# One gather of forty in a two-layer graph network is fetched row by row by SyncE and ScalarE

**Profiler page.** How to read it: one execution, slowest core, us unless ns; L and a number is a source line. 1 busy time by engine, 2 the same in 40 slices (tenths; PEclk the granted TensorE clock), 3 DMA queues, 4 the chain that set the end, 5 groups by cost and what they waited for, 6 DMA issues and landing times.

```text
span 3997.0 us, 49797 instructions
## 1 busy us (share of the span) xinstructions
PE 2052.9 (51%) x10314; PEld 1830.2 (46%) x10315; DVE 1485.7 (37%) x5462; ACT 338.4 (8%) x1214; POOL 2981.1 (75%) x3153
## 2 busy tenths in 40 slices
PE   1655556565666666656644444444444444444444
PEld 1655555555565555555633333333333333333433
DVE  7433334343444444444533333333333333333333
ACT  4211111111111111111100000000000000000000
POOL 6777777777777777777757777777777777777776
PEclk9777877777777777787755555555555555555555
DMA  6333333333333333333312222222222222222222
GB/s 180 90 80 80 80 80 85 80 85 80 85 85 85 85 85 85 85 85 85 87 44 53 53 53 53 58 53 58 53 57 58 53 57 58 58 57 57 62 58 55
DMA packets 304049, 287.54 MB, mean 72 GB/s; under 512 B 159596, under 2 KB 250536, under 8 KB 303796
## 3 DMA queue, kind: packets, MB, share of 16 engines
q0 software_dynamic: 100096, 205.00, 19.5%
q1 hardware_dynamic: 177362, 65.95, 6.9%
q10 hardware_dynamic: 26338, 14.43, 1.2%
HBM read 265.90 MB, written 19.25 MB: 71 GB/s over the span
## 4 chain that ended last, share of the span: by engine, by line
POOL 64%; issue 23%; PE 6%; DVE 3%; DMA 3%; POOLq 1%; ACT 0%; DVEq 0%; SPq 0%; ACTq 0%
POOL ring L395 64%; PE bank L918 2%; PE bank L922 2%; DMA ring<-h_table,idx 2%; DMA xs<-in_x 1%; PE bank L954 1%; POOLq L259 0%; PE bank L957 0%; PE bank L958 0%; DVE agg L730 0%; DVE xs L830 0%; DVE SS L650 0%; POOLq L393 0%; PE bank L964 0%; DVE stage L688 0%
## 5 line engine op out<-in xcount | busy, mean ns | idle before, releaser
L918 PE MATMUL bank<-SS,ring 128*128 128x128 f32 x6256 | 1381.0, 391 | 1754.1 <-DMA ring<-g_table,idx 1079.8
L918 PEld LDWEIGHTS bank<-SS,ring 128*128 128x128 f32 x6256 | 1199.0, 286 | 1952.7 <-issue 1598.4
L395 POOL DMA_INDIRECT ring<-g_table,idx x1564 | 1476.3, 944 | 502.3 <-issue 476.0
L395 POOL DMA_INDIRECT ring<-h_table,idx x1524 | 1439.4, 944 | 484.8 <-issue 452.3
L730 DVE TENSOR_TENSOR agg<-agg,bank 128x128 f32 (+1 forms) x1173 | 300.9, 284 | 2194.9 <-PE bank L918 1244.7
L922 PE MATMUL bank<-SS,es 128*66 128x128 f32 x3128 | 557.8, 339 | 0.0
L722 DVE TENSOR_SCALAR SS<-bank,dst_tab,w_tab 128x128 f32<-128x128 f32 x1564 | 531.9, 402 | 27.0 <-issue 16.2
L922 PEld LDWEIGHTS bank<-SS,es 128*66 128x66 f32 x3128 | 501.7, 183 | 0.0
L720 DVE TENSOR_SCALAR SS<-bank,dst_tab 128x128 f32<-128x128 f32 x1564 | 436.4, 339 | 151.5 <-issue 105.5
L495 ACT ACTIVATE es<-ef 128x256 f32<-128x256 f32 x390 | 162.7, 417 | 1381.0 <-DVE agg L730 1318.5
L534 ACT ACTIVATE stage<-agg 128x128 f32 x98 | 21.1, 295 | 1941.3 <-DVE agg L730 1941.3
(11 more groups left out here) (112 smaller groups left out, 513.8 us busy)
## 6 DMA issues: line engine op xcount, KB each, us to landing
ef<-in_edge_attr SPq DMA_DIRECT2D x390, 128.0 KB
ring<-g_table,idx POOLq DMA_INDIRECT x1564, 2.5
ring<-h_table,idx POOLq DMA_INDIRECT x1524
g_table<-gbuf ACTq DMA_DIRECT2D x14, 448.0 KB, 3.1
out_x<-xs ACTq DMA_DIRECT2D x13, 448.0 KB
h_table<-agg SPq DMA_DIRECT2D x2, 1792.0 KB, 8.2
idx<-in_src SPq DMA_DIRECT2D x156, 10.0 KB, 2.0
h_table<-agg SPq DMA_DIRECT2D x1, 1344.0 KB, 6.5
```

The costliest lines, as they stand in the source:

```text
L395: pool.indirect_dma_start(ring[0:rows, u, k * D:(k + 1) * D], None, table[:, :], bass.IndirectOffsetOnAxis(ap=idx[0:rows, u, k:k + 1], axi ...
L918: last = mm(ps[:, 0:P], ring[0:rows, slot, k * D:(k + 1) * D], tiles[0:rows, k, :], start=(k == 0), stop=(k == K - 1))
```

**Starting point.**

| what | value |
|---|---|
| time, median of 2 (lowest to highest) | 3995.65 us (3995.34 to 3995.96) |
| the profiled execution's span | 3997.0 us |
| POOL busy | 2981.1 us, 75% of the span |
| PE / PEld / DVE / ACT busy | 2052.9 / 1830.2 / 1485.7 / 338.4 us |
| chain that ended last, by engine | POOL 64%, issue 23%, PE 6%, DVE 3%, DMA 3% |
| chain that ended last, its largest line | POOL ring L395, 64% |
| gathers of layer 0 (h_table), layer 1 (g_table) | 1524, 1564 |
| first and last of them start at | 101.6 to 2004.2 us, 2031.1 to 3982.7 us |
| mean busy share of the 16 DMA engines | 0.31 to 0.35 in layer 0, 0.22 to 0.23 in layer 1 |

**Task.**

```python
h = jnp.maximum(_layernorm(x), 0.0)
m = edge_feat @ weight_edge + h[src]                  # layer 0
agg = jax.ops.segment_sum(m, dst, num_segments=12500)
norm = jnp.clip(deg, 1.0, None) ** (-0.5)
x = x + relu((agg * norm[:, None]) @ weight + bias)
h = jnp.maximum(_layernorm(x), 0.0)
# layer 1, with self loops; dinv from the weighted degree
xw = h @ W
x = x + relu(segment_sum(xw[row] * (dinv[row] * w * dinv[col])[:, None], col) + b)
```

**Patch.** The last of the four tiles of the last chunk of a turn (slot FU = 9, tile FK = 3) is no longer gathered by GpSimd, in turns 1 to 38 of layer 0 and all 39 turns of layer 1. SyncE loads the 128 row numbers as one row `idxr`; SyncE fetches rows 0 to 63 and ScalarE rows 64 to 127, eight registers and eight DMAs of one row (512 bytes) at a time. In layer 0 these steps of eight lie between the loads of edge features (SyncE) and the copies of edge features (ScalarE); in layer 1 all eight steps follow each other. Both start once the turn before has been added in full, and TensorE waits for the rows before the chunk of slot 9.

```diff
+        def fetch(eng, table, regs, lo, s):
+
+            eng.load(regs, idxr[0:1, lo:lo + FN])
+            for j, reg in enumerate(regs):
+                eng.dma_start(ring[lo + j:lo + j + 1, FU, FK * D:(FK + 1) * D],
+                              table[bass.ds(eng.snap(reg, min_val=0, max_val=N - 1), 1), :]).then_inc(s[j % 2], 16)
+
+        def fill(L, u, i):
+
+            if u != FU:
+                return 16 * K * (i + 1)
+            return 16 * (K - 1) * (i + 1) + (16 if L is L0 else 0)
...
+            def load_idxr(L, i, n):
+
+                if not (isinstance(n, int) and n == 0):
+                    sp.wait_ge(L.idxr_read, n)
+                sp.dma_start(idxr[:, :], src[bass.ds((i * U + FU) * CH, CH)]
+                             .rearrange("(o p k) -> o p k", o=1, k=K)[:, :, FK], allow_slow_non_contiguous=True).then_inc(L.idxr_in, 16)
+
+            def fetch_sp(L, table, step):
+                fetch(sp, table, fetch_regs, step * FN, L.rows_sp)
...
             with sp.Fori(2, IT) as i:
-                load_idx(L0, i, 0, lambda u: [(L0.got[u], 16 * K * i)])
+                load_idx(L0, i, 0, lambda u: [(L0.got[u], fill(L0, u, i - 1))])
                 for u in range(IL, U):
                     ef_load((i - 1) * U + u, u)
+                    fetch_sp(L0, h_tab, u - 2)
                 for u in range(IL - HU + 1):
                     ef_load(i * U + u, u)
-                load_idx(L0, i, 1, lambda u: [(L0.got[u], 16 * K * i)])
+                load_idxr(L0, i, i - 1)
+                load_idx(L0, i, 1, lambda u: [(L0.got[u], fill(L0, u, i - 1))])
+                sp.wait_ge(L0.idxr_in, 16 * i)
+                sp.sem_inc(L0.sp_turn, 1)
+                sp.wait_ge(L0.added, 2 * U * i)
+                sp.sem_inc(L0.sp_turn, 1)
                 for u in range(IL - HU + 1, IL):
                     ef_load(i * U + u, u)
+                    fetch_sp(L0, h_tab, u - 2)
 
...
             def body1(i):
-                for h in range(2):
-                    if isinstance(i, int):
-                        load_idx(L1, i, h, lambda u: [(L0.got[u], 16 * K * (IT + (u == 0)))])
-                    else:
-                        load_idx(L1, i, h, lambda u: [(L1.got[u], 16 * K * i)])
+                if isinstance(i, int):
+                    for h in range(2):
+                        load_idx(L1, i, h, lambda u: [(L0.got[u], fill(L0, u, IT - 1) + 16 * K * (u == 0))])
+                    sp.wait_ge(L0.idxr_read, IT - 1)
+                    load_idxr(L1, i, 0)
+                    sp.wait_ge(g_out, 16 * (NG + 1))
+                else:
+                    load_idx(L1, i, 0, lambda u: [(L1.got[u], fill(L1, u, i - 1))])
+                    load_idxr(L1, i, i)
+                    load_idx(L1, i, 1, lambda u: [(L1.got[u], fill(L1, u, i - 1))])
+                    sp.wait_ge(L1.added, U * i)
+                sp.wait_ge(L1.idxr_in, 16 * (i + 1))
+                sp.sem_inc(L1.sp_turn, 1)
+                for step in range(FH // FN):
+                    fetch_sp(L1, g_tab, step)
 
             loop(sp, IT, body1)
...
-                for k in range(K):
+                for k in range(K - 1 if u == FU and not (L is L0 and isinstance(i, int)) else K):
                     pool.indirect_dma_start(
                         ring[0:rows, u, k * D:(k + 1) * D], None, table[:, :],
...
+            def fetch_act(L, table, step):
+                fetch(act, table, fetch_regs, FH + step * FN, L.rows_act)
+                if step == FH // FN - 1:
+                    act.sem_inc(L.idxr_read, 1)
...
                     if L is L0 and not isinstance(i, int):
                         for u in range(U):
                             edge_cols(i, u)
+                            if u == 1:
+                                act.wait_ge(L0.idxr_in, 16 * i)
+                                act.wait_ge(L0.added, 2 * U * i)
+                                act.sem_inc(L0.act_turn, 1)
+                            if 1 <= u <= FH // FN:
+                                fetch_act(L0, h_tab, u - 1)
+                    if L is L1:
+                        if isinstance(i, int):
+                            act.wait_ge(g_out, 16 * (NG + 1))
+                        else:
+                            act.wait_ge(L1.added, U * i)
+                        act.wait_ge(L1.idxr_in, 16 * (i + 1))
+                        act.sem_inc(L1.act_turn, 1)
+                        for step in range(FH // FN):
+                            fetch_act(L1, g_tab, step)
...
-                    pe.wait_ge(L.got[u], 16 * K * fills)
+                    pe.wait_ge(L.got[u], fill(L, u, fills - 1))
+                    if u == FU:
+                        for s in L.rows_sp + L.rows_act:
+                            pe.wait_ge(s, 16 * FH // 2 * (fills - (L is L0)))
```

More of the change, by code:

```diff
@@ L63, in gnn_two_layers @@
     PAD = 64
+    FU, FK = U - 1, K - 1
+    FH = P // 2
+    FN = 8
     assert all((t * 147) >> 10 == t // G for t in range(NB + 1))
@@ L92, in gnn_two_layers @@
         meta = sb("meta", [1, NM, MW], i32)
+        idxr = sb("idxr", [1, P], i32)
         ident = sb("ident", [P, P])
@@ L202, in __init__ @@
                 self.addedx = sem(f"addedx{n}")
+                self.idxr_in = sem(f"idxr_in{n}")
+                self.sp_turn = sem(f"sp_turn{n}")
+                self.act_turn = sem(f"act_turn{n}")
+                self.idxr_read = sem(f"idxr_read{n}")
+                self.rows_sp = [sem(f"rows_sp{n}_{j}") for j in range(2)]
+                self.rows_act = [sem(f"rows_act{n}_{j}") for j in range(2)]
         L0, L1 = Layer(0), Layer(1)
@@ L291, in load_idx @@
             def load_idx(L, i, h, used):
-                for u in range(h * HU, (h + 1) * HU):
+                for u in reversed(range(h * HU, (h + 1) * HU)):
                     for s, n in used(u):
                         ge(sp, s, n)
+                        if u == FU:
+                            sp.sem_inc(L.sp_turn, 1)
                 sp.dma_start(idx[:, h * HU:(h + 1) * HU, :],
@@ L298, in load_idx @@
                              .rearrange("(u p k) -> p u k", u=HU, k=K)).then_inc(L.idx_in[h], 16)
+            fetch_regs = [sp.alloc_register(f"sp_row{j}") for j in range(FN)]
+            def load_idxr(L, i, n):
[5 more added lines that the diff above has]
+                fetch(sp, table, fetch_regs, step * FN, L.rows_sp)
             def load_idx_tail(L):
@@ L332, in _ @@
                 sp.dma_start(hg[:, lo:hi, :], hbuf[:, lo:hi, :]).then_inc(h_out[g], 16)
+            for g in range(NBT):
+                sp.wait_ge(h_out[g], 16)
             for h in range(2):
@@ L338, in _ @@
                 ef_load(c, c % U)
+                if c == U + 1:
+                    load_idxr(L0, 1, 0)
+                    sp.wait_ge(L0.idxr_in, 16)
+                    sp.wait_ge(L0.added, 2 * U)
+                if c >= U + 2:
+                    fetch_sp(L0, h_tab, c - U - 2)
             with sp.Fori(2, IT) as i:
-                load_idx(L0, i, 0, lambda u: [(L0.got[u], 16 * K * i)])
+                load_idx(L0, i, 0, lambda u: [(L0.got[u], fill(L0, u, i - 1))])
                 for u in range(IL, U):
                     ef_load((i - 1) * U + u, u)
+                    fetch_sp(L0, h_tab, u - 2)
                 for u in range(IL - HU + 1):
                     ef_load(i * U + u, u)
-                load_idx(L0, i, 1, lambda u: [(L0.got[u], 16 * K * i)])
+                load_idxr(L0, i, i - 1)
[4 more added lines that the diff above has]
+                sp.sem_inc(L0.sp_turn, 1)
                 for u in range(IL - HU + 1, IL):
                     ef_load(i * U + u, u)
+                    fetch_sp(L0, h_tab, u - 2)
             load_idx_tail(L0)
@@ L506, in tail_cols @@
                                ).then_inc(es_ready, 1)
+            fetch_regs = [act.alloc_register(f"act_row{j}") for j in range(FN)]
+            def fetch_act(L, table, step):
+                fetch(act, table, fetch_regs, FH + step * FN, L.rows_act)
+                if step == FH // FN - 1:
+                    act.sem_inc(L.idxr_read, 1)
             grp = act.alloc_register("act_group")
@@ L575, in _ @@
                     act.wait_ge(final_ok, 1)
+                    for g in range(NBT):
+                        act.wait_ge(h_out[g], 16)
                 loop(act, IT, body)
```

**Effect.** Run time went up by 0.73%.

The changed kernel takes 4025.85 us (median of 2, 4023.93 to 4027.76) against 3995.65 us; the ratio is 1.0073 with a 95% interval from 1.0044 to 1.0103. It is slower by 0.7%, and outside the range on record.

The account below looks back on a forecast made before the run. GpSimd's gathers were taken to bound both layers, 40 a turn in 50 us. From 3996 us, 96 us came off for 77 gathers and 25 us were added for layer 0's node-group turns: 3925 us, range 3893 to 4010 us.

Parts of the forecast that it names:

- what a gather is worth: GpSimd, both layers: gathers come every 1.249 us; removing 77, all on the path, saves 96 us.
- layer 1: Layer 1: the rows fit into GpSimd's 48.7 us turn, so the full 49 us of 39 turns are gained.
- The cost of a row: Row DMAs on SyncE and ScalarE: 0.40 to 0.45 us a row with register work and loading, 26 to 29 us for 64.
- The rest of a turn: Layer 0, ScalarE: copies, gaps and the last chunk's products add about 15 us to the rows' 29, making 44 us.
- The rival branch for a slower kernel: Layer 0, ScalarE: rows at 0.55 us make 51 us a turn, about 4200 us; chance of over 2% slower 0.13.
- I charge 25 us for that: Layer 0's later turns, groups in most: the ring's slack runs out or is missing at the layer's end; 25 us lost.
- the chain's lengths: Layer 0, ScalarE's turn: 44 us without a node group; with one, 15.6 us in series, 60 us.
- the slack of the ring: Layer 0: slack runs out in later turns, or is missing at the layer's end; covered by the 25 us charge.
- ScalarE's rows on the path: Layer 0: ScalarE does rows after the previous turn's add, between edge copies, in series with node groups; 60 us with a group.

**Why the prediction was wrong.**

The prediction was 3925 us (3893 to 4010), by this sum: 3996, less 96 for 77 gathers at 1.249 us, plus 25 for turns in layer 0 in which node groups stand in series with ScalarE's rows. Measured were 4025.85 us.

**The main cause of the measured outcome.** In layer 0 the row fetches form a closed chain that is longer than GpSimd's turn once node groups come often. SyncE issues 64 row DMAs in eight steps (38.8 us), the last row lands, the last chunk is multiplied and added, and only that add opens the next turn's rows: 45.4 us, plus 16.8 us in series for each node group (the finishing of 7 node blocks). Over the 19 later turns, with ten groups, this makes 54.3 us a turn, where 39 gathers take 48.7 and 40 gathers took 50.0. From turn 2 to turn 18, with two groups, the same kernel kept to GpSimd's 48.8 us. With one DMA fetching two rows in layer 0, so half the DMA instructions for the same bytes and packets (the second row is the table's next one, so this kernel leaves out half of the right rows), the ratio to the kernel before fell from 1.0073 to 0.9761: the chain's turn fell to 31.9 us and the whole gain of 96 us appeared.

**Right: what a gather is worth, and layer 1.** Gathers stayed 1.249 us apart, undisturbed by 9856 small DMAs. Layer 1 gained 49.2 us in the changed kernel. With the rows fetched in layer 1 only, the kernel took 3957.51 us where the kernel before took 4004.99 us beside it, 47.5 us less.

**A size that was low, and one that was high.** The cost of a row was put at 0.40 to 0.45 us, 26 to 29 us for 64. Row DMAs are issued 0.42 us apart, but the load of eight registers adds 0.73 us and some gap: from one register load to the next load of edge features took 1489.26 - 1484.82 = 4.44 us, 0.555 us a row, about 35 us for 64. The rest of a turn had been put at 15 us and was some 10, since most copies and loads on ScalarE run beside SyncE. The two misses nearly cancel, by luck: 44 us foreseen and 45.4 measured without a group, 60 foreseen and 62.1 measured with one. The rival branch for a slower kernel, that a row of 0.55 us would make 51 us a turn and 4200 us in all, had the right row and the wrong rest.

**The step that failed: "I charge 25 us for that".** This was the price for the turns in which a node group stands in series with the rows. The prediction had the chain's lengths nearly right and then did not multiply them out, but let the slack of the ring (GpSimd may be ten chunks ahead of the adds) stand for the difference. Slack delays the start of a wait by its own size; it can't pay for a mean that stays slower. The mean from the prediction's own numbers would have been 44 + 15.6 x 10 / 19 = 52.2 us a turn against 48.7, some 67 us over 19 turns. Measured, it is 19 x (54.3 - 48.7) = 107 us. It agrees with the gathers of layer 0: without a new wait they would have ended 38 x 1.249 = 47.5 us earlier, and they ended 60.2 us later, 107.7 us in all. 14.1 us more passed between the layers (26.9 before, 41.0 after). The last row of layer 0 is issued only at 2077.0 us, 12.6 us after GpSimd's last gather, and the last node group begins behind it. The cost is 122 us, where 25 were charged: of the 97 us that were missing, 42 lie in not multiplying out, some 40 in the chain's lengths (1.4 us in each of 19 turns, over 1 us in each of ten groups) and 14 in the join of the layers.

**Which engine.** The prediction put ScalarE's rows on the path. With two rows in each of ScalarE's DMAs in layer 0 the ratio was 1.0096, no gain; with two rows in each of SyncE's instead it was 0.9948. SyncE also loads edge features and indices, its steps are 4.8 us apart and ScalarE's 4.45. ScalarE is close behind: with SyncE relieved the pace only fell from 54.3 to 52.2 us a turn. The node group is the part that ScalarE does put on the path, because SyncE's loads of edge features wait for its copies.

**What looked like the cause and was not.** GpSimd waited 99.9 us for indices in layer 0, because SyncE's index loads stand in its program behind the rows. With the indices loaded a turn ahead, for which layer 0's turns had to be written twice in the loop bodies, the ratio was 1.0166, and 1.0167 for the same loops with the indices as they were. Between these two the wait for indices fell from 135.6 to 29.8 us and the wait for adds rose from 64.1 to 166.9 us: the waits only moved.

**Open.** With layer 0's turns written twice in the loop bodies of SyncE and GpSimd, and nothing else changed, the ratio was 1.0167 instead of 1.0073. In that trace SyncE's loop returns in every second turn, with a pause of 3.0 to 3.4 us instead of 0.8. In such a turn SyncE needs 43.7 to 44.1 us from its first load of edge features to the load of the row numbers, in the others, the last one apart, 41.0 us, as in the changed kernel. Nine times 2.9 us are 26 of the 29 us that the 19 later turns lost (55.9 against 54.3 us a turn). The rest of the 42 us between the two profiled executions was lost ahead of these turns, and no run places it. With two rows in each of ScalarE's DMAs the pace was 54.8 us, not faster but slightly slower than 54.3; why, no run shows. That slack pays for nothing of a slower mean is argued: no run changed the ring's depth. That the chain would vanish if rows could be fetched before the turn before has been added (a buffer of their own) was not tried.

**What to carry to other kernels.**

When work is taken off the engine that sets the pace and given to idle ones, follow the receiving engines around the loop: from the wait that lets them begin, through their issue time and the last consumer, back to that wait, with everything that stands in series in some turns, and compare the mean of this loop, not its best turn, with the pace. Buffers ahead of a loop whose mean is too slow delay the loss by their depth and do not make the loop faster (argued here, as no run changed their depth). The name in the longest new wait (here the indices) can be only the first place where a slower loop shows: give that thing early and see whether the wait goes away or moves.

**What the runs showed of the hardware that was not expected.**

- A DMA of one row of 512 bytes with its address from a register keeps SyncE for 0.228 us, with its register work 0.42 us from one to the next; one of two rows takes 0.237 us on SyncE and 0.243 us on ScalarE. So the second row adds about 0.01 us: the instruction, not the row, is what costs.
- 9856 such DMAs, from two queues beside GpSimd's, changed neither the gathers' duration (0.944 us) nor their landing (2.5 us).
- Returning to the start of a loop body of two turns made SyncE pause 3.0 to 3.4 us, against 0.82 us for a body of one turn (turns 19 to 38, those returns at which it waited for nothing else). The larger of the two queues of kind "instruction" moved 360 packets instead of 253. The Trainium skill, page "Runtime: NRT & Kernel Launch", section "Instruction fetch mechanics", says that a taken branch to code outside the fetched window must wait for a fetch; the pause and the packets agree, but no run here shows the window's size.
